# Wk and Wv in one transfer each, and products of zeros in three of TensorE's waits

## What was changed

Wk and Wv are fetched by one transfer each instead of one for each chunk, and have a semaphore of their own, for which the first product with them waits. TensorE gets a new step, `keep` (letter z): products of zeros into the accumulator's bank before it is used, 15 before the first turn of x, 8 before the fifth turn of keys and 10 before the fourth M. VectorE writes the zeros first of all. TensorE's wait for the identity moves behind the first `keep`.

```diff
+KEEP = (15, 8, 10,)
 ORDER = {
-    "PE": "xpppppppxppxppppxppppxpppxppqpppxppkxppqpppkqppppqkppppppkpppMMpppqkMMMwMkMMMqppppMMrpwpMMpppwpppMMr"
+    "PE": "zxpppppppxppxppppxppppxpppxppqpppxppkxppqpppkqppppqkppppppkpppMMpppqzkMzMMwMkMMMqppppMMrpwpMMpppwppp"
...
             for c in range(DC):
-                sp.dma_start(w_qkv[:, c, 0:D], wq[c * P:(c + 1) * P, :]).then_inc(wqkv_in[c], 16)
+                sp.dma_start(w_qkv[:, c, 0:D], wq[c * P:(c + 1) * P, :]).then_inc(wq_in[c], 16)
...
-            for c in range(DC):
-                for w, lo, hi in ((wk, D, QK), (wv, QK, QKV)):
-                    act.dma_start(w_qkv[:, c, lo:hi], w[c * P:(c + 1) * P, :]).then_inc(wqkv_in[c], 16)
+            for w, lo, hi in ((wk, D, QK), (wv, QK, QKV)):
+                act.dma_start(w_qkv[:, :, lo:hi], w.rearrange("(c p) n -> p c n", p=P)).then_inc(wkv_in, 16)
...
+            dve.memset(drained[:, 0:P], 0.0).then_inc(zeros_made, 1)
...
+            def keep(i):
+                if i == 0:
+                    pe.wait_ge(zeros_made, 1)
+                rows = slice(0, P if i == 0 else ROW)
+                for _ in range(KEEP[i]):
+                    pe.matmul(bank[:, ACC_BANK, 0:P], drained[rows, 0:P], drained[rows, 0:P], start=True, stop=True)
+
             def x_turn(t):
+                if t == 0:
+                    pe.wait_ge(made, 2)
                 pe.wait_ge(xn_done, t + 1)
...
                 if t == 0 and i % 2 == 0:
-                    pe.wait_ge(wqkv_in[c], 48)
+                    pe.wait_ge(wq_in[c], 16)
+                if (t, i) == (0, 1):
+                    pe.wait_ge(wkv_in, 32)
...
-            pe.wait_ge(made, 2)
```

More of the change, by code:

```diff
@@ L100, in blocks_needed @@
     return max(need) + 1
+KEEP = (15, 8, 10,)
 LETTERS = {
-    "PE": {"x": "x_turn", "p": "project", "q": "q_turn", "k": "k_turn", "w": "w_turn", "M": "max",
+    "PE": {"z": "keep", "x": "x_turn", "p": "project", "q": "q_turn", "k": "k_turn", "w": "w_turn", "M": "max",
            "S": "score", "V": "value", "r": "rows", "b": "back", "l": "linear", "m": "merge", "o": "out"},
@@ L115 @@
 ORDER = {
-    "PE": "xpppppppxppxppppxppppxpppxppqpppxppkxppqpppkqppppqkppppppkpppMMpppqkMMMwMkMMMqppppMMrpwpMMpppwpppMMr"
[L117 to L122, removed]
+    "PE": "zxpppppppxppxppppxppppxpppxppqpppxppkxppqpppkqppppqkppppppkpppMMpppqzkMzMMwMkMMMqppppMMrpwpMMpppwppp"
+          "MMrpqpppkMwMSMqSMSMSVSSMVrSMlSMSlMSVVSMMllSMMVVrMSbSVVSMSlSMMlMSlMlMMVrSVSbMSVVrSMSVSMbVMMSVVSkMSbSM"
+          "SVrMMSllMMSllMSVSMSVrMVSMlMMSVMMlllMSVVMSSbVMMllMMMllSSVMSbMSVSSMVrVMMMlllMSVMMSlSMVMSbSVVMMSllMSMlS"
+          "MlMSVSMSVrMSMbSMVVSMSVSMMllSMSVVVMMSlSMlSMVMSSVMSMmSMVMSMVrSbSMMooMSMoSMoMSVSMSVMSMVrSMVmMMSVMSbSVMS"
+          "MoSMVMSMVMSoMMSooSMSVMSSVVMMrSVmMMSVMSVMSbSMSVMMSVSMoMMSooSMMVSSoSMMrVSMVVMmSMVSMbSMVMMSoSMoSMSoMSMV"
+          "MSoSMVSMSVSMSVrMSVVMMSVSMbSSMVSSMVSMSVSSMVSSSMVVVSSSbVSrSSVVmSSSooSSVVSSSVoSVVmSSSVbVSSoooSSSVVmSSSo"
+          "ooVVVVmbomoomommooo",
     "ACT": "dnxdndxnddxnxdnndxdvxsvqnnvxxsqksqkvqksksvqkvswkqrwvwrsqkvwEqEEEErEEEEEEsDgErEEEEEEDgrEEEDErEEEDEkEE"
@@ L151, in sequences @@
         "PE": {
+            "keep": [(i,) for i in range(len(KEEP))],
             "x_turn": of_tiles,
@@ L360, in build @@
         out_done = [sem(f"out_done{t}") for t in range(NT)]
-        wqkv_in = [sem(f"wqkv_in{c}") for c in range(DC)]
-        wout_in, wlin_in, rope_in = map(sem, ("wout_in", "wlin_in", "rope_in"))
-        zeroed, made = map(sem, ("zeroed", "made"))
+        wq_in = [sem(f"wq_in{c}") for c in range(DC)]
+        wkv_in, wout_in, wlin_in, rope_in = map(sem, ("wkv_in", "wout_in", "wlin_in", "rope_in"))
+        zeroed, made, zeros_made = map(sem, ("zeroed", "made", "zeros_made"))
         stats_done, mean_done, eps_done, std_done, rstd_done, shift_done, xn_done = map(
@@ L921, in project_out @@
                     last.then_inc(projected, 1)
-            pe.wait_ge(made, 2)
-            walk("PE", {"x_turn": x_turn, "project": project, "q_turn": q_turn, "k_turn": k_turn, "w_turn": w_turn, "max": score_for_max, "rows": turn_rows, "score": score, "value": value, "back": turn_back,
+            walk("PE", {"keep": keep, "x_turn": x_turn, "project": project, "q_turn": q_turn, "k_turn": k_turn, "w_turn": w_turn, "max": score_for_max, "rows": turn_rows, "score": score, "value": value, "back": turn_back,
                         "linear": linear, "merge": merge, "out": project_out})
```

## What the kernel has to compute

```python
xn = layernorm(x)
q, k, v = rope(xn @ Wq), rope(xn @ Wk), xn @ Wv
scores = causal(q @ k.T / sqrt(16))          # each k, v serves 4 query heads
s = (softmax(scores) @ v) @ Wo
g = silu(xn @ ternary(weight).T)             # ternary by groups of 128, times their scale
out = x + s * g
```

## The kernel as it stood

| | |
|---|---|
| median of 3 runs | 351.42 us (351.14 to 356.95) |
| profiled execution: time, span | 351.65 us, 349.9 us |
| busy: PE, DVE, ACT, POOL | 93%, 75%, 57%, 23% |
| mean granted TensorE clock | 0.985 |

### Its profile

One profiled execution on the slowest core, in us unless ns is written; L12 is line 12 of the kernel. 1 busy time (PEld: TensorE's weight loads), 2 busy tenths in 40 slices (PEclk: granted clock), 3 DMA queues, 4 the chain that ended last, 5 costly groups with the idle time before them and its releaser, 6 DMA issues.

```text
span 349.9 us, 6416 instructions
## 1 busy us (share of the span) xinstructions
PE 325.4 (93%) x2048; PEld 156.3 (45%) x2048; DVE 261.5 (75%) x732; ACT 200.8 (57%) x282; POOL 82.0 (23%) x131
## 2 busy tenths in 40 slices
PE   0899997999999999999999999999999999999983
PEld 0456765655444453445444434434434344434431
DVE  1568879679798878998998899998999987501016
ACT  2255543116756765346566574765757678998710
POOL 3013544321323222203201102105012030411421
PEclk9999999599999999999999999999999999999999
DMA  8620046000225323202110002012301200040003
GB/s 256 238 60 1 2 74 103 6 4 5 46 38 169 80 51 49 51 4 47 26 23 6 1 2 49 18 33 44 97 2 22 59 1 36 3 154 2 0 2 120
DMA packets 12063, 17.32 MB, mean 49 GB/s; under 512 B 2496, under 2 KB 4288, under 8 KB 12032
## 3 DMA queue, kind: packets, MB, share of 16 engines
q1 hardware_dynamic: 10592, 16.26, 19.6%
q10 hardware_dynamic: 1440, 0.66, 0.7%
HBM read 8.26 MB, written 2.36 MB: 30 GB/s over the span
## 4 chain that ended last, share of the span: by engine, by line
PE 75%; issue 8%; DVE 4%; ACT 4%; DMA 2%; POOL 2%; SPq 2%; ACTq 2%; POOLq 0%; DVEq 0%
PE bank L874 17%; PE bank L840 14%; PE bank L858 12%; PE bank L808 12%; PE bank L891 7%; PE bank L918 5%; DMA qst<-q_high 2%; PE bank L829 2%; SPq L455 2%; PE bank L882 2%; DVE bank L707 2%; ACT probs L604 1%; PE bank L789 1%; POOL x_ring L539 1%; ACTq L548 1%
## 5 line engine op out<-in xcount | busy, mean ns | idle before, releaser
L604 ACT ACTIVATE probs<-bank 128x1024 f32<-128x1024 f32 (+2 forms) x160 | 145.6, 938 | 64.3 <-PE bank L858 63.5
L707 DVE CUSTOM_DVE_ANT_0 bank<-bank,causal 128x128 f32<-128x128 f32 (+3 forms) x256 | 118.4, 520 | 21.3 <-PE bank L840 20.5
L702 DVE TENSOR_REDUCE m_neg<-bank 128x2 f32<-128x1024 f32 x64 | 77.1, 1222 | 8.8 <-PE bank L840 8.2
L874 PE MATMUL bank<-probs,v_all 128*32 128x512 f32 (+3 forms) x768 | 77.3, 495 | 0.0
L532 POOL TENSOR_SCALAR_AFFINE_SELECT probs<-probs 128x512 f32<-128x512 f32 x64 | 40.5, 636 | 156.6 <-ACT probs L604 156.5
L840 PE MATMUL bank<-kst,qst 48*128 48x512 f32 (+3 forms) x384 | 67.4, 395 | 5.0 <-DVE m_neg L707 1.6
L858 PE MATMUL bank<-qst,kst 50*128 50x512 f32 (+3 forms) x384 | 66.6, 386 | 1.6 <-DVE m_neg L707 0.8
L840 PEld LDWEIGHTS bank<-kst,qst 48*128 48x128 f32 x384 | 34.5, 188 | 45.6 <-issue 41.1
L858 PEld LDWEIGHTS bank<-qst,kst 50*128 50x128 f32 x384 | 34.7, 184 | 43.9 <-issue 41.7
L808 PE MATMUL bank<-w_qkv,xnT 128*128 128x256 f32 (+1 forms) x128 | 49.7, 528 | 0.9 <-ACT xnT L564 0.9
L707 DVE DVE_READ_ACCUMULATOR2_ANT m_neg<- 128x1 f32 x256 | 35.8, 140 | 0.0
(11 more groups left out here) (64 smaller groups left out, 214.0 us busy)
## 6 DMA issues: line engine op xcount, KB each, us to landing
x_ring<-L_attn_x SPq DMA_DIRECT2D x16, 256.0 KB, 3.4
qst<-q_high SPq DMA_DIRECT2D x64, 64.0 KB, 2.3
qst<-q_low SPq DMA_DIRECT2D x32, 64.0 KB, 2.3
out<-x_ring SPq DMA_DIRECT2D x8, 256.0 KB, 2.1
w_qkv<-L_attn_Wq SPq DMA_DIRECT2D x4, 256.0 KB, 4.4
probs<-L_ffn_weight SPq DMA_DIRECT2D x1, 1024.0 KB, 9.5
w_qkv<-L_attn_Wo SPq DMA_DIRECT2D x1, 1024.0 KB, 5.9
qst<-m_home SPq DMA_DIRECT2D x32, 8.0 KB
```

Of the source, the lines that this page charges most:

```text
L604: act.activation(to, pair_view(b, p, w), ACT.Exp, scale=SM_SCALE).then_inc(exp_done, 1)
L702: dve.tensor_reduce(to, pair_view(b, p, w), AX.X, ALU.max, negate=True).then_inc(max_taken, 1)
L707: last = dve.tensor_tensor_reduce(scores, scores, causal[:, W - w:W], -1.0, -LOWEST, ALU.add, ALU.min, accum_out=to[:, i, r:r + 1])
L874: last = pe.matmul(bank[j * 2 * HD:(j + 1) * 2 * HD, ACC_BANK, W - w:W], v_all[:, g, kt, :], probs[:, r % PROBS, j, W - w:W], start=(kt == ...
```

## Forecast, written ahead of the run

Bound until 20 us by a chain through ScalarE's transfers and table load, then TensorE, VectorE's maxima, and from 60 us TensorE at half clock. 2.4 + 1.5 + 3.3 - 0.4 = 6.8 us gained, so 344.6 us, range 341.3 to 349.5.

## On the chip

Run time went down by 1.1%.

| | before | after |
|---|---|---|
| median, us | 351.64 (351.14 to 356.95, 6 runs) | 348.95 (346.85 to 350.41, 6 runs) |
| ratio, 95% interval | | 0.9886 (0.984 to 0.9931) |
| profiled execution: time, span, us | 351.65, 349.9 | 350.19, 348.5 |
| mean granted TensorE clock | 0.985 | 0.980 |

The kernel became 1.1% faster by the ratio, whose interval lies clear of 1 (the two medians alone are 2.69 us, 0.8%, apart). The six times fall into two groups, 346.85 to 347.71 with a mean granted clock of 0.985 to 0.989, and 350.19 to 350.41 with 0.971 to 0.980; the profile is of an execution of the second.

A forecast was written before the change was run, and what follows sets the result against it.

The forecast's parts named there:

- three terms of the gain: Fewer transfer issues on ScalarE 2.4 us, quicker first projections 1.5 us, TensorE's clock kept up after two waits 3.3 us.
- ScalarE's issues: At the start: six fewer transfer issues let the table load for the first square root begin sooner, 2.4 us gained.
- A faster pace at the start: First 14 projection matmuls: products of zeros run before x arrives bring the faster pace forward, 1.5 us counted, at most 2.6.
- The fear that the idle gap behind the zeros undoes the faster pace: At the start: TensorE's idle gap after the zeros may undo some of the quicker projections' gain of up to 2.6 us.
- The zeros at the waits: Two waits for maxima: small products about fill the second, 3.3 us gained, zeros cost 0.4; seven in ten the drop goes.
- The gain is kept to the end: Whole kernel after the start: all behind hangs on TensorE's order of work, so the 6.8 us gained stay.
- The way to the other side: Projection waits for all Wk and Wv, x shares transfers, zeros land on path, clock falls elsewhere: 353 us; slower 0.03.

## Afterwards

### Why the prediction was right in direction and too large

The prediction was a gain of 6.8 us, 344.6 us (341.3 to 349.5). Measured: 348.95 us, a ratio of 0.9886 (0.984 to 0.9931), inside the range and 4.4 us above the forecast. That it lies inside is no proof of the working: of the three terms of the gain, the two for the start came out larger at the start than counted and were then lost in part, and the third brought nothing that the runs tell.

The main cause of the gain is the start: the turn after the first projections begins at 13.70 instead of 18.05 us, 4.35 us sooner. With the start's two changes alone (transfers and 15 products) the kernel took 0.9925 of before (0.989 to 0.996). The main cause of what is missing is lost clock further on: in the profiled execution a second stretch at half the granted clock, from 85.6 to 95.9 us, ahead of which the lead over before was 4.5 us and behind it 0.6. With six small products in the short waits before it, the stretch was gone and the kernel took 346.44 us, against 348.99 for the changed kernel on the same chip; no execution of the one overlaps with the other's, and the median of their mean granted clocks rose from 0.982 to 0.993.

Point by point:

- **ScalarE's issues, 2.4 us expected: right in kind, a little small.** The table load began at 2.89 instead of 6.30 us, 3.4 us sooner, since the issues of the rope tables shortened too (0.53 and 0.46 us instead of 0.76 and 0.78). The square root then waited for the variance (ready at 4.96). With the transfers alone the first turn began at 6.24 instead of 9.18, 2.9 us sooner. In the changed kernel the zeros ran over by 1.1 us, to 7.58, and left 1.6 us of it.
- **A faster pace at the start, 1.5 us expected: too small.** The first seven products, 14 instructions, took 5.00 us instead of 7.10 and the four instructions of the first turn 0.45 instead of 1.10 us: 2.75 us in all. The forecast's 4.5 us for the 14 at the later pace was itself too low: they are four wide products, 0.86 us each later on, and three narrow ones of 0.43, so 4.7 us. The fear that the idle gap behind the zeros undoes the faster pace didn't hold: with the old transfers and the zeros at the start TensorE idled 2.53 us behind them, and the same products still took 5.00 us. In the records the granted clock reads 1.00 in all of these stretches, before and after; only the durations tell the pace. The Trainium skill, page "TensorE: Matmul & The Clock Gate", section "What's actually happening", says that "the default state is throttled, and activity releases the throttle". As far as durations can tell, this case's traces agree: without zeros the first seven products took 7.10, 6.62 and 8.00 us in three executions, with them 5.00 in each of five.
- **The zeros at the waits, 3.3 us gained for 0.4 us of cost: the step that failed.** It took the small products to about fill the waits, 0.86 and 1.33 us, and the drop of the clock to go, with seven chances in ten. But each product is two instructions of about 0.12 us, and the 18 products take 4.1 us on TensorE. They shortened the slow stretch near 60 us (61.7 to 65.1 instead of 59.6 to 69.8) but did not prevent it, and the time came out even: the zeros at the waits alone gave 1.001 (0.9983 to 1.0038). They did buy clock (the median of the mean granted clocks rose from 0.981 to 0.989 without the new start), and cost as much as it gave. Beside the start they gave nothing that the intervals tell: 0.9925 (0.989 to 0.996) without them, 0.9886 and 0.9889 (0.9845 to 0.9932) with them; a gain of some 1 us isn't ruled out.
- **"The gain is kept to the end": failed.** All behind the start does hang on the order of the work, but the clock isn't part of that order. Every profile with an earlier start showed a second slow stretch beginning between 83 and 87 us, except the one with the waits there filled. With the transfers and first zeros alone, 5.2 us of lead at 79 us became 0.1 at 97.
- **The way to the other side, 353 us**, had two parts right: the zeros at the start landed on the path (1.1 us), and the clock fell once more, at another place. The wait for all of Wk and Wv did not show: the first projections ran without a break.

That an earlier start goes with a lower clock is not a matter of one profile. The mean granted clock was 0.971 to 0.985, median 0.981, in 27 executions of the kernel before; with the transfers and the zeros at the start it was 0.962 to 0.979, median 0.971, in 12, and with the transfers alone 0.967 to 0.981, median 0.971, in 9, all on one chip. And the time follows it: of those 12 executions the four at 0.962 took 350.77 to 351.71 us, the five from 0.976 to 0.979 took 347.04 to 347.68.

What stays open: why an earlier start costs clock, and why a given execution falls into the second stretch or not. The short waits alone don't call it. The kernel before had the same ones (TensorE busy 3.91 us of the 5 from 85 to 90), as had the kernel with only the zeros at the two waits (3.85 of 5), and neither has a second stretch in its profile. That they have a part in it is shown by filling them. How much clock each of the two steps of zeros near 50 us buys alone wasn't tried, nor a smaller number of them, nor the filled waits near 80 us without the 18 products.

### What to carry to other kernels

Give a gain of time at the start a second check: list the places further on where the engine has short waits, look at the granted clock behind each, and compare the mean granted clock over many executions, as one profile shows only one of them. Count the instructions of a filler product in the trace, not in the source, and size it to the wait: six products in 1.4 us of waits brought 2.5 us here, 18 in 2.2 us of waits brought nothing that the intervals tell. When a change only moves a clock stretch, compare the lead at fixed instructions ahead of and behind it, not the share of busy time.

### What the runs showed of the hardware

- Waits of 0.2 to 0.55 us, which left TensorE 3.85 us busy in 5, stood ahead of a fall from 2.4 to 1.2 GHz that lasted 10.2 us, and in that fall TensorE was busy without a break (5.00 us of 5.00 from 85 to 90 and from 90 to 95). With the waits filled there was no fall. In the kernel before, and in the one with zeros at the two earlier waits only, the same waits stood 4.5 and 6.2 us later and no fall followed in the profile.
- The same kernel's clock fell at 61.7 and 85.6 us in one execution and at 59, 83 and 123 us in another, and stayed low for 3.4 to 10.2 us each time. The same page of the Trainium skill, in the same section, calls the warm-up run-variable; the 15 products of zeros, which took 6.46, 5.75, 5.15, 6.21 and 5.20 us in five executions, agree.
- The row of the granted clock reads 1.00 from 0 to 15 us while four transposes took 1.10 us against 0.45 later. At the start of this kernel it doesn't show the pace; the durations do.
- Within one kernel the time goes with the mean granted clock of the execution: with the two changes of the start alone, 351.1 us at 0.962 in the profiled execution and 347.04 us at 0.976 in the fastest.
